# VectorE's order of steps at the start of each pass of a two-layer graph network

## What was changed

Where a pass has one before it, VectorE's steps are put in another order in its first six pairs of units (jj is the pair). In pair 0 the comparisons of units 1 and 3 come ahead of the two XORs of the pass before; formerly unit 1's came behind them and unit 3's behind the sums. In pair 1, the AND of unit 3 goes ahead of a v1 step. In pairs 2 to 5, ANDs go ahead of the finishing steps, which are spread out over later pairs, and of the XORs and the operand's parts, where those stood in between. The parts of the operand's last quarter move a step later, ScalarE's casts of them with it. No step is added or removed; pass 0 has its order of before.

```diff
--- before.py
+++ after.py
@@ -348,11 +348,10 @@
         EARLY_MIDDLES = [2]
         for h in range(1, HEADS):
             at = (2 * h - 1) * PAIRS
-            V1_HIGHS.update({at + 5: (h, 0), at + 7: (h, 1), at + 10: (h, 2), at + 11: (h, 3)})
-            V1_RESTS.update({at + 5: (h, 0), at + 7: (h, 1), at + 10: (h, 2), at + 11: (h, 3)})
-            V1_MIDDLES.update({at + 6: (h, 0), at + 9: (h, 1), at + 11: (h, 2), at + 12: (h, 3)})
-            V1_LOWS.update({at + 6: (h, 0), at + 9: (h, 1), at + 11: (h, 2), at + 12: (h, 3)})
-            V1_PRODUCTS[at + 10] = (h, 3)
+            V1_HIGHS.update({at + 5: (h, 0), at + 7: (h, 1), at + 10: (h, 2), at + 12: (h, 3)})
+            V1_RESTS.update({at + 5: (h, 0), at + 7: (h, 1)})
+            V1_MIDDLES.update({at + 6: (h, 0), at + 9: (h, 1), at + 11: (h, 2), at + 13: (h, 3)})
+            V1_LOWS[at + 6] = (h, 0)
 
         added = [u for u in range(HEADS * 2 * NU) if u % NU not in FLIPPED]
         flipped = [u for u in range(HEADS * 2 * NU) if u % NU in FLIPPED]
@@ -1204,54 +1203,77 @@
                         compare_second(h, g, jj, k)
                     keep_near(h, g, jj, k)
 
-                if at * 2 >= EARLY:
-                    take(0)
-                if before and jj == 0:
+                def near(k):
+                    keep_near(h, g, jj, k)
+
+                if not before:
+                    if at * 2 >= EARLY:
+                        take(0)
+                    if at == 0:
+                        first_quarter()
+                        second_half()
+                        row_exponents()
+                        v1_product(nc.vector, dve, 0, 1)
+                    if at == 2:
+                        v1_low(dve, *V1_LOWS[at])
+                    if at == 1:
+                        near(1)
+                    elif at * 2 >= EARLY:
+                        take(1)
+                elif jj == 0:
+                    near(0)
+                    compare_second(h, g, 0, 1)
+                    compare_second(h, g, 1, 1)
                     flip_far(*before, NU - 2)
                     flip_far(*before, NU - 1)
-                if before and jj == 1:
+                    near(1)
+                elif jj == 1:
+                    near(0)
                     sums(*before)
+                    near(1)
                     if g == 0:
-                        v1_low(dve, *V1_LOWS[at])
-                if before and jj == 3:
+                        v1_low(dve, h, 1)
+                elif jj == 2:
+                    take(0)
+                    take(1)
+                    flip_far(h, g, 1)
+                    if g == 0:
+                        v1_first_rest(dve, h, 2)
+                    flip_far(h, g, 3)
+                elif jj == 3:
+                    take(0)
+                    fin_factors(*before)
+                    take(1)
+                    if g == 0:
+                        v1_low(dve, h, 2)
+                        v1_product(nc.vector, dve, h, 3)
+                elif jj == 4:
+                    take(0)
                     fin_both(*before)
-                if before and jj == 4:
+                    take(1)
+                    fin_den(*before)
+                    if g == 0:
+                        v1_first_rest(dve, h, 3)
+                elif jj == 5:
+                    take(0)
+                    fin_reciprocal(*before)
                     fin_add_lone(*before)
-                if at == 0:
-                    first_quarter()
-                    second_half()
-                    row_exponents()
-                if at == 2:
+                    take(1)
+                    if g == 0:
+                        v1_low(dve, h, 3)
+                    fin_rows(*before)
+                else:
+                    take(0)
+                    take(1)
+                if not before and jj == 2:
+                    flip_far(h, g, 1)
+                    flip_far(h, g, 3)
+                if at in V1_LOWS and at > 2:
                     v1_low(dve, *V1_LOWS[at])
-                if at == 0:
-                    v1_product(nc.vector, dve, 0, 1)
-                if at == 1:
-                    keep_near(0, 0, 1, 1)
-                elif at * 2 >= EARLY:
-                    take(1)
-                if jj == PAIRS - 1:
-                    flip_far(h, g, NU - 4)
-                    flip_far(h, g, NU - 3)
-                elif jj == 2:
-                    for n in range(4):
-                        flip_far(h, g, n)
-                elif jj > 3:
-                    flip_far(h, g, 2 * jj - 4)
-                    flip_far(h, g, 2 * jj - 3)
-                if at in V1_LOWS and at > 2 and jj > 1:
-                    v1_low(dve, *V1_LOWS[at])
-                if before and jj == 2:
-                    fin_factors(*before)
                 if at in V1_RESTS:
                     v1_first_rest(dve, *V1_RESTS[at])
-                if before and jj == 3:
-                    fin_den(*before)
-                if at in V1_PRODUCTS:
+                if not before and at in V1_PRODUCTS:
                     v1_product(nc.vector, dve, *V1_PRODUCTS[at])
-                if before and jj == 3:
-                    fin_reciprocal(*before)
-                if before and jj == 4:
-                    fin_rows(*before)
 
             def statistics(g):
                 for n in range(GB):
```

## What the kernel has to compute

```python
N = 4096                                   # rows; 128 features; 4 heads of 32
h = relu(layernorm(x))
x = x + L0(h, adj)                         # masked softmax over all rows, one head
h = relu(layernorm(x))
x = x + L1(h, adj)
# L1, the layer in which the change lies:
h = (x @ W).reshape(N, 4, 32)
e = si[:, :, None] + sj.T[None, :, :]      # si, sj: a row's two scores in each head
e = where(e > 0, e, 0.2 * e)
attn = softmax(where(adj[:, None, :] > 0, e, -9e15), axis=-1)
out = einsum('nhm,mhd->nhd', attn, h).reshape(N, 128)
return gamma * layernorm(out) + beta       # and x is added
```

## The kernel as it stood

| | |
|---|---|
| time, median of 3 runs | 689.91 us (689.24 to 689.91) |
| profiled execution, its own time | 689.83 us |
| its span in the profile | 688.0 us |
| TensorE busy | 614.9 us (89%) |
| VectorE busy | 557.8 us (81%) |
| ScalarE busy | 499.3 us (73%) |
| GpSimd busy | 169.4 us (25%) |
| chain that ended last | PE 61%, DVE 28%, ACT 5%, issue 3%, DMA 2% |

### Profiler output for the unedited kernel

The page is one execution under the profiler, slowest core; times in us unless marked ns, Lnnn a source line. Parts: engine busy times, 40 slices in busy tenths (PEclk is TensorE's granted clock), DMA queues, the critical chain, the costliest instruction groups (busy, mean ns, idle before and its releaser), DMA issues.

```text
span 688.0 us, 22436 instructions
## 1 busy us (share of the span) xinstructions
PE 614.9 (89%) x9998; PEld 532.0 (77%) x9998; DVE 557.8 (81%) x950; ACT 499.3 (73%) x444; POOL 169.4 (25%) x218
## 2 busy tenths in 40 slices
PE   0889999999999985899999899998999998999970
PEld 0775666666666654899998898998998997998870
DVE  5885766646646667998998989989989989989988
ACT  0774654554654576999799797897997997997732
POOL 1000122222213222233232233223223322312330
PEclk9999999999999996999999999999999999999995
DMA  6874799998998502884895795876777866868862
GB/s 232 344 268 175 286 419 345 353 360 316 347 360 323 213 16 79 154 170 121 168 179 125 138 185 125 167 145 160 141 141 171 163 157 124 166 149 156 154 169 78
DMA packets 31711, 138.31 MB, mean 201 GB/s; under 512 B 3840, under 2 KB 8832, under 8 KB 22144
## 3 DMA queue, kind: packets, MB, share of 16 engines
q0 software_dynamic: 15360, 54.53, 40.4%
q1 hardware_dynamic: 15248, 81.93, 31.4%
q10 hardware_dynamic: 1008, 0.43, 0.2%
HBM read 82.28 MB, written 4.26 MB: 126 GB/s over the span
## 4 chain that ended last, share of the span: by engine, by line
PE 61%; DVE 28%; ACT 5%; issue 3%; DMA 2%; SPq 0%; DVEq 0%; ACTq 0%
PE ps L1489 31%; PE ps L1411 23%; DVE arena_a L931 6%; DVE arena_b L1128 4%; DVE arena_a L922 4%; PE ps L1369 4%; ACT arena_a L694 3%; DVE arena_a L1116 2%; PE ps L1353 2%; DMA arena_b<-in_x_dram 2%; DVE arena_b L1116 1%; DVE arena_b L1143 1%; DVE arena_b L931 1%; DVE cent_hT L1258 1%; PE ps L1347 1%
## 5 line engine op out<-in xcount | busy, mean ns | idle before, releaser
L1489 PE MATMUL ps<-arena_b,arena_a 128*128 128x99 bf16 x6144 | 293.2, 208 | 16.8 <-DVE arena_a L931 12.8
L1489 PEld LDWEIGHTS ps<-arena_b,arena_a 128*128 128x128 fp8e4 x6144 | 280.3, 98 | 23.6 <-DVE arena_a L931 15.2
L694 ACT ACTIVATE arena_a<-arena_a,nsj 128x2048 int8<-128x2048 f32 x128 | 245.6, 1991 | 19.2 <-PE ps L1489 19.2
L1411 PE MATMUL ps<-arena_b,adjT 128*128 128x388 bf16 x1024 | 174.4, 327 | 1.5 <-DVE arena_b L895 1.5
L1411 PEld LDWEIGHTS ps<-arena_b,adjT 128*128 128x128 fp8e4 x1024 | 99.0, 97 | 67.8 <-issue 1.8
L592 ACT ACTIVATE adjT<-ps 128x1024 uint16<-128x1024 uint16 x64 | 62.4, 1020 | 93.0 <-PE ps L1369 92.9
L931 DVE TENSOR_TENSOR arena_a<-arena_a,adjT 128x1024 uint32<-128x1024 uint32 x96 | 116.3, 1224 | 11.3 <-ACT arena_a L694 4.8
L539 POOL DMA_DIRECT2D arena_a<-adjT x80 | 77.3, 966 | 149.4 <-PE ps L1489 149.4
L1489 PE MATMUL ps<-arena_b 128*128 128x99 bf16 x2048 | 100.4, 207 | 5.1 <-DVE arena_b L931 4.5
L1489 PEld LDWEIGHTS ps<-arena_b 128*128 128x128 fp8e4 x2048 | 93.9, 97 | 6.3 <-DVE arena_b L931 6.3
L694 ACT ACTIVATE arena_b<-arena_a,nsj 128x2048 int8<-128x2048 f32 x48 | 92.5, 1991 | 0.8 <-PE ps L1489 0.8
(11 more groups left out here) (161 smaller groups left out, 474.5 us busy)
## 6 DMA issues: line engine op xcount, KB each, us to landing
arena_a<-in_adj_dram SPq DMA_DIRECT2D x64, 1024.0 KB, 7.2
arena_a<-adjT POOLq DMA_DIRECT2D x80, 512.0 KB, 6.1
arena_a<-si_rows SPq DMA_DIRECT2D x8, 1024.0 KB, 4.3
arena_b<-adjT POOLq DMA_DIRECT2D x16, 512.0 KB, 4.8
arena_b<-in_x_dram SPq DMA_DIRECT2D x4, 512.0 KB, 7.4
arena_b<-in_x_dram POOLq DMA_DIRECT2D x16, 128.0 KB, 6.0
x_rows<-arena_b POOLq DMA_DIRECT2D x16, 128.0 KB, 2.7
arena_a<-x_rows SPq DMA_DIRECT2D x2, 1024.0 KB, 5.6
```

The costliest lines, as they stand in the source:

```text
L694: return nc.scalar.activation(unit_i8[slot(u)][:, :, p], srow[g], ACT.Sign, scale=-1.0, bias=nsj[:, h, 2 * n + p:2 * n + p + 1])
L1411: last = nc.tensor.matmul(ps_l0[s % 2][B % 2], adj_f8[:, J // 2, B * P:(B + 1) * P, J % 2], v0[:, J, :], start=(J == 0), stop=(J == NB - 1))
L1489: return nc.tensor.matmul(ps_acc[:, n // 2, at:at + W1], unit_f8[slot(u)][:, n * P:(n + 1) * P, p], v1[:, group].rearrange("q s c -> q (s ...
```

## Forecast, written ahead of the run

VectorE was taken to bound a pass's start, TensorE the part behind NEAR 6. Gains of 6.6 us (first-half) and 4.8 us (second-half passes) made 11.4 us, less 1 us for the last pass: 679.5 us, range 675 to 686.

## Measured

The edit saved 1.7% of the run time.

The kernel after took 676.92 us (median, 676.63 to 679.04), the kernel before, measured beside it, 689.58 us: 12.66 us less, a ratio of 0.9825 with a 95% interval from 0.9803 to 0.9847. The span of the profiled execution fell from 688.0 to 674.8 us, and VectorE's 950 instructions are the same in number.

The account below looks back on a forecast made before the run.

Parts of the forecast that it names:

- steps put into VectorE's idle time: Start of a pass: two comparisons of 1.21 us each go where VectorE stood 1.64 us ahead of the last XOR.
- three waits of TensorE: First-half pass: TensorE waits for ANDs 1.18 us ahead of NEAR 3, 0.63 ahead of NEAR 5, 1.43 ahead of NEAR 6.
- 2.2 us for each of three first-half passes: First-half passes with a pass ahead of them: gain of 2.2 us each, 6.6 us in all.
- a floor of some 47.7 us: First-half pass: can't get shorter than VectorE's 46.79 us of busy time with about 1 us of handshakes.
- 1.2 us each: Four second-half passes: gain of 1.2 us each, 4.8 us in all; TensorE's 46.0 us and the sums' start remain.
- less 1 us for the last one: Last pass: 1 us taken off the forecast gain because it also carries statistics.
- Some 0.8 us: First-half pass: the part of TensorE's 0.63 us to 1.43 us waits forecast to stay, some 0.8 us ahead of NEAR 5.
- NEAR 6 was to come about 3 us earlier: First-half pass: with unit 3's AND about 2.4 us earlier, NEAR 6 starts about 3 us earlier.
- TensorE set the pace behind NEAR 6: Rest of a pass behind NEAR 6: 640 matmuls run without a break in 28.74 us, 45 ns each.
- The danger named: Pass starts: late unit 0 delays XORs, each holding FAR products up to 1.2 us; about 698 us; slower had 0.06.

## Review

### Why the prediction was right

The prediction was 679.5 us with a range from 675 to 686, faster with a chance of 0.88; the kernel took 676.92 us against 689.58 us. NEAR n and FAR n are TensorE's products with the near and the far mask of unit n; a first-half pass is one over the first half of the rows (g = 0), a second-half pass one over the other. Point by point:

- **The main cause.** The change is faster because two comparisons of unit masks, one formerly behind the XORs and one behind the sums that read the banks, both on VectorE's way to the masks that TensorE waits for, now stand ahead of the XORs, where VectorE had time: it stood up to 1.64 us ahead of a pass's last XOR, waiting for TensorE. The two take 2.42 us, so they don't fit into that wait alone; the rest is taken from the XORs, which end 0.9 us later against TensorE and still in time. With this move alone the kernel took 679.93 us against 690.08 us, 10.15 us less. The remaining 2.5 us of the whole change's gain need the rest of it.
- **Idle time against path time.** The prediction held that steps put into VectorE's idle time cost nothing, while the same steps behind the sums hold TensorE up. With one additional step of 1.35 us in each of seven passes the kernel took 689.79 us with the step in the idle place (against 690.08 us without it) and 698.79 us with the step behind the sums. VectorE takes its steps in the program's order, so a step that waits holds up all behind it, and a step that stands ahead of a needed one delays it by its length. The Trainium skill's page "TensorE: Matmul & The Clock Gate", section "Architectural detail: the array is 16× 32×32, not 1× 128×128", states that VectorE's queue is strictly first in, first out; these two runs agree with that, with 0 and 1.24 us a pass.
- **Two parts, different waits.** The prediction named three waits of TensorE, 1.18, 0.63 and 1.43 us ahead of NEAR 3, 5 and 6. The comparisons' move takes the first away and leaves 1.31 us of the last. The rest of the change alone, with ANDs ahead of finishing and operand steps, takes the last away and leaves 0.56, 0.26 and 0.83 us ahead of NEAR 3, 4 and 5; it took 686.30 us, 3.78 us less than before. In the first-half pass of head 2 the two win 1.86 and 0.78 us, and together, in the whole change, 2.65 us: there they add up. In the second-half passes they don't: by the starts of the last far products the four won 5.87 us with the comparisons' move alone, 1.51 us with the rest alone and 5.20 us with both (one profiled execution each, the first of them 0.9 us below the median of its kernel). So on top of the comparisons' move, the rest wins in first-half passes alone.
- **What was mis-sized.** The gain was put at 2.2 us for each of three first-half passes, from a floor of some 47.7 us (VectorE's 46.79 us of busy time and about 1 us of handshakes), which would allow 2.5. The three won 2.65, 2.65 and 2.42 us. That of head 2 took 47.56 us, with VectorE busy 46.29 us and idle for 1.27. So the floor was nearly right; VectorE's busy time, taken as fixed, was 0.5 us less with the same 52 instructions, and why isn't shown. The four second-half passes were put at 1.2 us each, less 1 us for the last one with its statistics; they won 1.02, 0.83, 1.56 and, in the last, 1.79 us. The deduction was wrong: the statistics do cost TensorE a wait in the last pass, but this wait was there before (1.69 us, and 1.48 us after), while the waits ahead of NEAR 3 and 5 (0.56 and 0.63 us), which go, are those of the other second-half passes. In sum 10.4 us were forecast and 12.9 us won.
- **What stayed.** Some 0.8 us were forecast to stay ahead of NEAR 5, and 0.59 us did. NEAR 6 was to come about 3 us earlier: from the start of the last far products it came at 15.48 us where it had come at 18.79, 3.31 us earlier. Of this 0.66 us was given back in the same pass, at a wait of 0.51 us ahead of NEAR 12. The prediction had TensorE set the pace behind NEAR 6; there it no longer did. The wait comes with the steps that the rest of the change moves: with that rest alone it is 0.66 us, with the comparisons' move alone there is none. Two paths to unit 12's AND end nearly together: VectorE's comparison, behind the last low part of the operand and the finishing of rows, at 492.79 us, and ScalarE's, behind a cast of the operand that had waited 0.56 us for VectorE, at 492.88 us. Which moved step counts isn't shown.
- **The other side.** The danger named was that XORs now behind the comparisons come late when ScalarE delivers unit 0 late. ScalarE does deliver it late, by 0.83 us in the first-half pass of head 2, before as after, and the XORs do end later against TensorE: 0.5 us ahead of the products that need them (459.07 to 459.58 us), where 1.4 us were left before. The room sufficed; no product waited for an XOR.

The way to unit 12's AND in the chain of the kernel after that ended last (start us, us, what):

```profile
484.64 0.66 ACT arena_b L408
485.30 3.78 ACT arena_a L693 x2
489.08 3.80 ACT arena_b L693 x2
...
492.90 1.24 DVE arena_a L930
```

and TensorE's timeline there:

```profile
494.27 5.87 PE L1511 MATMUL ps<-arena_b,arena_a 128*128 128x99 bf16 x128 [0.51 <-DVE arena_a L930]
```

The waits of the seven passes, as engine, line, what it waited for, us in total, times, and longest, in the kernel before:

```profile
DVE arena_b L1116 <- PE ps L1489: 16.6, 13, 1.6
...
PE ps L1489 <- DVE arena_a L931: 11.9, 15, 1.7
...
PE ps L1489 <- DVE arena_b L931: 4.3, 3, 1.4
```

and in the kernel after:

```profile
DVE arena_a L930 <- ACT arena_a L693: 5.7, 7, 1.3
PE ps L1511 <- DVE arena_a L930: 4.9, 7, 1.5
...
DVE arena_a L921 <- PE ps L1511: 3.1, 7, 0.7
...
DVE arena_b L1115 <- PE ps L1511: 2.5, 2, 1.6
...
PE ps L1511 <- DMA arena_a<-adjT: 1.9, 4, 0.7
```

Both sides of the mutual wait shrank together: TensorE's for ANDs from 16.2 to 4.9 us, VectorE's ahead of XORs and comparisons from 16.6 to 5.6 us (2.5 us of each stand at the end of the last pass, whose XORs keep their place). The 11.3 us off TensorE's waits for ANDs are most of the gain.

Open stays what the later place of the operand's last quarter does by itself, and how the gain of the first part divides between its two comparisons; no run separated them. The trace with the comparisons' move alone gives a hint: against TensorE the sums start 0.47 us earlier and unit 3's AND, behind them, 1.86 us earlier, as much as the pass won.

### What to carry to other kernels

When two engines take turns in waiting for each other, look for the place where the one that is late in one stretch stands idle in another, and move independent work there from behind the point that the other engine waits for. Before a larger reordering, the two places can be priced by one more step of known length, put once into each: here 1.35 us a pass cost nothing in one and 1.24 us in the other. A floor from busy time is better taken per pass, and the waits of each pass read for themselves: the last pass, which seemed the exception for its statistics, had the same waits to lose as the other second-half passes.

### What was not expected of the hardware

With the path through VectorE shorter, another came up in second-half passes: the adding DMA that turns a near mask into a far mask. In the chain of the kernel after that ended last (start us, us, what) it stands with 5.61 us in the second-half pass of head 2:

```profile
513.80 5.61 DMA arena_a<-adjT
```

and TensorE, in its timeline, waits 0.28 us for it ahead of FAR 0:

```profile
519.46 3.02 PE L1511 MATMUL ps<-arena_b,arena_a 128*128 128x99 bf16 x64 [0.28 <-DMA arena_a<-adjT]
```

In all TensorE waited 1.9 us for such transfers in the seven passes; before, the stretch showed no such wait of its matmuls. So in these passes the transfer, and no longer VectorE's ANDs, sets when the far products start.
